# A graph network's first layer: three buffers instead of two, and the third bf16 part made on GpSimd

**Trace summary.** The page is one execution under the profiler, slowest core; times in us unless marked ns, Lnnn a source line. Parts: engine busy times, 40 slices in busy tenths (PEclk is TensorE's granted clock), DMA queues, the critical chain, the costliest instruction groups (busy, mean ns, idle before and its releaser), DMA issues. The chain is left out here.

```text
span 4960.6 us, 70656 instructions
## 1 busy us (share of the span) xinstructions
PE 2699.0 (54%) x21110; PEld 1687.9 (34%) x21110; DVE 3842.2 (77%) x9123; ACT 2601.7 (52%) x5276; POOL 3257.2 (66%) x3388
## 2 busy tenths in 40 slices
PE   7777766676667766663998333333333333333333
PEld 7644444444444444442888111111111111111113
DVE  8999888888888988884998276666776666766664
ACT  4166666566656666661222455555555555555552
POOL 0057777777777777777200677777777777777773
PEclk9555555555555555555666655555555555555555
DMA  5222222222222222224875534444444444444431
GB/s 60 64 80 88 88 87 88 77 88 87 88 77 88 88 88 78 87 72 107 171 155 90 112 109 127 127 127 123 120 120 127 127 127 117 119 127 128 127 94 36
DMA packets 691470, 507.85 MB, mean 102 GB/s; under 512 B 588445, under 2 KB 605213, under 8 KB 691108
## 3 DMA queue, kind: packets, MB, share of 16 engines
q1 hardware_dynamic: 573012, 246.99, 21.1%
q0 software_dynamic: 108736, 196.93, 13.1%
q10 hardware_dynamic: 9360, 59.56, 3.1%
HBM read 289.96 MB, written 213.26 MB: 101 GB/s over the span
## 5 line engine op out<-in xcount | busy, mean ns | idle before, releaser
L625 POOL DMA_INDIRECT records<-rec,place x1612 | 1550.8, 962 | 747.3 <-issue 463.5
L1398 POOL DMA_INDIRECT got_a<-kv_table,idx_a x1612 | 1526.2, 947 | 502.3 <-issue 486.9
L861 DVE SCALAR_TENSOR_TENSOR same_before<-p_src,src_f,before 128x128 bf16<-128x128 f32 x1612 | 774.3, 534 | 0.0
L1563 DVE TENSOR_TENSOR prod<-got_a,wide 128x1664 f32<-128x1664 f32 x62 | 117.0, 1888 | 591.6 <-DMA got_a<-kv_table,idx_a 591.6
L668 PE MATMUL p_src<-fields,select 3*128 3x512 bf16 x434 | 248.3, 572 | 561.5 <-DVE same_before L861 561.1
L1419 PE MATMUL p_z<-attr_t,w_t 128*128 128x512 f32 x248 | 219.0, 987 | 608.1 <-ACT soft L1463 608.1
L1423 PE MATMUL p_a<-relu,w_t 128*128 128x512 f32 x248 | 229.0, 1027 | 503.7 <-DVE relu L1547 315.2
L643 PE MATMUL p_look<-table_low,lo_hot_t 128*128 128x98 bf16 x1612 | 410.1, 281 | 0.0
L643 PE MATMUL p_look<-table_rest,lo_hot_t 128*128 128x98 bf16 x1612 | 409.6, 280 | 0.0
L643 PE MATMUL p_look<-table,lo_hot_t 128*128 128x98 bf16 x1612 | 402.3, 278 | 0.0
L731 ACT ACTIVATE h_gated<-p_h,gate_s 128x64 f32<-128x64 f32 x1586 | 372.3, 315 | 40.7 <-ACT gate_s L725 1.7
(11 more groups left out here) (371 smaller groups left out, 8148.8 us busy)
## 6 DMA issues: line engine op xcount, KB each, us to landing
sums<-packed_a ACTq DMA_DIRECT2D x62, 936.0 KB, 3.9
q_starts<-zero_q SPq DMA_DIRECT2D x62, 884.0 KB
rec_r<-records SPq DMA_DIRECT2D x124, 442.0 KB, 5.1
qin<-q_starts SPq DMA_DIRECT2D x62, 884.0 KB, 7.1
attr_a<-records SPq DMA_DIRECT2D x62, 442.0 KB, 5.0
records<-rec,place POOLq DMA_INDIRECT x1612
got_a<-kv_table,idx_a POOLq DMA_INDIRECT x1612
stage<-in_edge_attr SPq DMA_DIRECT2D x61, 416.0 KB, 3.9
```

The source lines that it names most:

```text
L625: nc.gpsimd.indirect_dma_start(k.records, bass.IndirectOffsetOnAxis(ap=place[b][:, t:t + 1], axis=0), rec[b][:, t, :], None).then_inc(s_se ...
L861: last = v.scalar_tensor_tensor(same_before[:, first:first + j + 1, :].rearrange("p g e -> p (g e)"), p_src[:, 0:(j + 1) * P], k.src_f[:, ...
L1398: nc.gpsimd.indirect_dma_start(got[b][:, t, :], None, k.kv_table, bass.IndirectOffsetOnAxis(ap=idx[b][:, t:t + 1], axis=0)).then_inc(s_got ...
```

**Old kernel.**

| what | value |
|---|---|
| time, median of 3 executions | 4964.63 us (4963.8 to 4966.23) |
| the profiled execution | 4962.35 us, span 4960.6 us |
| the stage: first `rel` to the last matmul's copy out | about 2312.7 to 2712.9 us |
| mean granted TensorE clock, 2500 to 2680 us | 0.69 of full speed |
| VectorE busy, 2500 to 2680 us | 172.3 of 180 us |
| TensorE busy in the same stretch | 161.6 of 180 us |
| DMA in the same stretch | 76% of 16 engines, 150 GB/s |
| ScalarE's cast `high`, one | 1.58 us |
| VectorE's `rel`, one | 0.2 us |
| a load of `rec`, issue to landing | 5.1 us median, two transfers per chunk |

**Computes.**

```python
head = entity_emb[edge_index[0]]
tail = entity_emb[edge_index[1]]
head_rel = jnp.concatenate([head, relation_emb[edge_type]], axis=-1)
neighbor_emb = jax.nn.sigmoid(head_rel @ att_w + att_b) * tail
aggr_emb = jax.ops.segment_sum(neighbor_emb, edge_index[0], num_segments=N_ENTITIES)
return jnp.tanh(aggr_emb @ W_w.T + W_b)
```

**Change tried.** All chunk buffers (`rec`, `rel`, `lo`, `high`, `rest`, `low`) exist three times; `rec` keeps only the 68 words that are loaded. The subtraction that makes `low` moves from VectorE to GpSimd. GpSimd issues one gather into `second` after each of the first 48 of them, where it issued all 48 at the start. Waits on earlier chunks reach three chunks back. `s_split` becomes one semaphore per buffer.

```diff
+    B = 3
-        rec = [tile(f"rec_r{b}", [P, T, REC]) for b in range(2)]
+        rec = [tile(f"rec_r{b}", [P, T, REC - DST]) for b in range(B)]
-        low = [tile(f"low{b}", [P, T, D], BF16) for b in range(2)]
+        low = [tile(f"low{b}", [P, T, D], BF16) for b in range(B)]
...
+        def lowest(eng, b, tiles):
+
+            mid = rest[b][:].rearrange("p t d -> p (t d)").bitcast(BF16).rearrange("p (t d e) -> p t d e", d=D, e=2)
+            return eng.tensor_tensor(low[b][:, 0:tiles, :], rest[b][:, 0:tiles, :], mid[:, 0:tiles, :, 1], ALU.subtract)
...
-                        wait(sp, s_rest, 2 * i + b - 1)
+                        wait(sp, s_rest, n - B + 1)
...
-                for h in range(SECOND):
+                def straddling(h):
                     nc.gpsimd.indirect_dma_start(
                         second[:, h, :], None, by_pair,
                         bass.IndirectOffsetOnAxis(ap=k.idx2[:, h + 1:h + 2], axis=0)).then_inc(s_second, 16)
...
                     if not slow:
-                        pool.sem_inc(k.s_passed, 1)
+                        for n in range(CHUNKS + SECONDS):
+                            pool.wait_ge(s_rest, n + 1)
+                            lowest(nc.gpsimd, n % B, T if n < CHUNKS else tiles2).then_inc(s_split[n % B], 1)
+                            if n < SECOND:
+                                straddling(n)
                         return
...
-                    pe.wait_ge(s_split, n + 1)
+                    pe.wait_ge(s_split[b], n // B + 1)
...
-                    wait(act, s_used, n - 1)
+                    wait(act, s_used, n - B + 1)
...
-                    wait(dve, s_used, n - 1)
+                    wait(dve, s_used, n - B + 1)
...
                     v.tensor_tensor(rest[b][:, 0:tiles, :], of[:, :, H0 - DST:REC - DST], high[b][:, 0:tiles, :], ALU.subtract).then_inc(s_rest, 1)
-                    dve.wait_ge(s_rest, n + 1)
-                    mid = rest[b][:].rearrange("p t d -> p (t d)").bitcast(BF16).rearrange("p (t d e) -> p t d e", d=D, e=2)
                     c.wait()
-                    v.tensor_tensor(low[b][:, 0:tiles, :], rest[b][:, 0:tiles, :], mid[:, 0:tiles, :, 1], ALU.subtract).then_inc(s_split, 1)
+                    if slow:
+                        dve.wait_ge(s_rest, n + 1)
+                        lowest(v, b, tiles).then_inc(s_split[b], 1)
```

More of the change, by code:

```diff
@@ L929, in relation_layer @@
         got = tile("got_r", [P, T, D])
[L930 to L933, removed]
-        low = [tile(f"low{b}", [P, T, D], BF16) for b in range(2)]
+        rel = [tile(f"rel{b}", [P, T], BF16) for b in range(B)]
+        lo = [tile(f"lo_r{b}", [P, P, T], BF16) for b in range(B)]
+        high = [tile(f"high{b}", [P, T, D], BF16) for b in range(B)]
+        rest = [tile(f"rest_r{b}", [P, T, D]) for b in range(B)]
+        low = [tile(f"low{b}", [P, T, D], BF16) for b in range(B)]
         acc = ctx.enter_context(nc.psum_tensor("acc", [P, 7 * 512], F32))
         zeros = tile("zeros_r", [1, 512], BF16)
-        s_zero, s_second, s_idx, s_got, s_in, s_high, s_rest, s_split, s_used, s_all, s_dve, s_passed, s_ends = (
-            sem(n + "_r") for n in ("s_zero", "s_second", "s_idx", "s_got", "s_in", "s_high", "s_rest", "s_split", "s_used",
+        s_zero, s_second, s_idx, s_got, s_in, s_high, s_rest, s_used, s_all, s_dve, s_passed, s_ends = (
+            sem(n + "_r") for n in ("s_zero", "s_second", "s_idx", "s_got", "s_in", "s_high", "s_rest", "s_used",
                                     "s_all", "s_dve", "s_passed", "s_ends"))
-        s_rec = [sem(f"s_rec_r{b}") for b in range(2)]
+        s_rec, s_split = ([sem(f"{n}{b}") for b in range(B)] for n in ("s_rec_r", "s_split_r"))
         records_v = k.records.rearrange("(n s p e) c -> n p s e c", s=TS, p=P, e=SUPER)
@@ L954, in second_rows @@
         def second_rows(m):
-            return second[:, m * S2:(m + 1) * S2, :].rearrange("p s (e c) -> p (s e) c", e=SUPER)
+            return second[:, m * S2:(m + 1) * S2, :].rearrange("p s (e c) -> p (s e) c", e=SUPER)[:, :, DST:REC]
+        def lowest(eng, b, tiles):
+            mid = rest[b][:].rearrange("p t d -> p (t d)").bitcast(BF16).rearrange("p (t d e) -> p t d e", d=D, e=2)
+            return eng.tensor_tensor(low[b][:, 0:tiles, :], rest[b][:, 0:tiles, :], mid[:, 0:tiles, :, 1], ALU.subtract)
         with nc.Block() as block:
@@ L961, in body @@
                 def body(i):
-                    for b in range(2):
-                        wait(sp, s_rest, 2 * i + b - 1)
+                    for n in (2 * i, 2 * i + 1):
+                        wait(sp, s_rest, n - B + 1)
                         for e in range(SUPER):
-                            sp.dma_start(rec[b][:].rearrange("p (s e) c -> p s e c", e=SUPER)[:, :, e, DST:REC],
-                                         records_v[bass.ds(i * 2 + b, 1), :, :, e, DST:REC].rearrange("n p s c -> (n p) s c")).then_inc(s_rec[b], 16)
+                            sp.dma_start(rec[n % B][:].rearrange("p (s e) c -> p s e c", e=SUPER)[:, :, e, :],
+                                         records_v[n:n + 1, :, :, e, DST:REC].rearrange("n p s c -> (n p) s c")).then_inc(s_rec[n % B], 16)
                 each(body)
@@ L994, in way @@
                     if not slow:
-                        pool.sem_inc(k.s_passed, 1)
+                        for n in range(CHUNKS + SECONDS):
[3 more added lines that the diff above has]
+                                straddling(n)
                         return
+                    for h in range(SECOND):
+                        straddling(h)
                     each(body)
@@ L1007, in _, with add @@
                     nc.tensor.matmul(acc[:, j * 512:(j + 1) * 512], zeros[:, 0:P], zeros[:], start=True, stop=True)
-                def add(n, b, tiles, to):
+                def add(n, tiles, to):
+                    b = n % B
                     pe.wait_ge(s_high, n + 1)
-                    pe.wait_ge(s_split, n + 1)
+                    pe.wait_ge(s_split[b], n // B + 1)
                     mid = rest[b][:].rearrange("p t d -> p (t d)").bitcast(BF16).rearrange("p (t d e) -> p t d e", d=D, e=2)
@@ L1028, in body @@
                     for b in range(2):
-                        add(2 * i + b, b, T, lambda j: bass.ds(block_at(b * TS + j), D))
+                        add(2 * i + b, T, lambda j: bass.ds(block_at(b * TS + j), D))
                 each(body)
@@ L1033, in _ @@
                 for m in range(SECONDS):
-                    add(CHUNKS + m, m % 2, tiles2, lambda j: slice((m * S2 + j + 1) * D, (m * S2 + j + 2) * D))
+                    add(CHUNKS + m, tiles2, lambda j: slice((m * S2 + j + 1) * D, (m * S2 + j + 2) * D))
                 pe.wait_ge(s_used, CHUNKS + SECONDS)
@@ L1039, in _, with copy @@
             def _(act):
-                def copy(n, b, of, tiles):
+                def copy(n, of, tiles):
                     act.wait_ge(s_in, n + 1)
-                    wait(act, s_used, n - 1)
-                    nc.scalar.copy(high[b][:, 0:tiles, :], of[:, :, H0:REC]).then_inc(s_high, 1)
+                    wait(act, s_used, n - B + 1)
+                    nc.scalar.copy(high[n % B][:, 0:tiles, :], of[:, :, H0 - DST:REC - DST]).then_inc(s_high, 1)
                 def body(i):
-                    for b in range(2):
-                        copy(2 * i + b, b, rec[b][:], T)
+                    for n in (2 * i, 2 * i + 1):
+                        copy(n, rec[n % B][:], T)
                 each(body)
                 for m in range(SECONDS):
-                    copy(CHUNKS + m, m % 2, second_rows(m), tiles2)
+                    copy(CHUNKS + m, second_rows(m), tiles2)
                 act.wait_ge(s_all, 1)
@@ L1060, in _, with split @@
                 v.memset(zeros[:], 0.0).then_inc(s_zero, 1)
-                def split(n, b, of, base, tiles, slow, arrived):
+                def split(n, of, base, tiles, slow, arrived):
+                    b = n % B
                     arrived()
@@ L1065, in split @@
                         wait(dve, s_got, SCATTERED * n if not isinstance(n, int) or n <= CHUNKS else SCATTERED * CHUNKS + 16 * tiles2 * (n - CHUNKS))
-                        v.tensor_copy(idx[:, 0:tiles], of[:, :, DST]).then_inc(s_idx, 1)
+                        v.tensor_copy(idx[:, 0:tiles], of[:, :, 0]).then_inc(s_idx, 1)
                         dve.wait_ge(s_got, SCATTERED * (n + 1) if not isinstance(n, int) or n < CHUNKS else SCATTERED * CHUNKS + 16 * tiles2 * (n - CHUNKS + 1))
-                        c.then(v.tensor_tensor(of[:, :, H0:REC], got[:, 0:tiles, :], bc(of[:, :, GATE], 2, D), ALU.mult))
-                    wait(dve, s_used, n - 1)
-                    c.mark(v.tensor_tensor(rel[b][:, 0:tiles].rearrange("p (s e) -> p s e", e=SUPER), of[:, :, SRC].rearrange("p (s e) -> p s e", e=SUPER),
+                        c.then(v.tensor_tensor(of[:, :, H0 - DST:REC - DST], got[:, 0:tiles, :], bc(of[:, :, GATE - DST], 2, D), ALU.mult))
```

(14 more changed lines are left out.)

**Effect.** Slower: a run takes 1.1% more time than it did.

| | before | after |
|---|---|---|
| time, median | 4964.22 us (4 executions) | 5020.73 us (4 executions) |
| ratio after to before | | 1.0114, 95% interval 1.0101 to 1.0127 |
| span of the profiled execution | 4960.6 us | 5019.2 us |
| last scatter of the sorting stage starts | 2300.3 us | 2320.2 us |
| last matmul of the changed stage starts | 2712.5 us | 2771.0 us |

The kernel became 56.5 us slower. In the profiled executions the difference is 58.6 us, and all but 0.1 us of it is there by the end of the changed stage. It has two parts. The time from the last scatter (an indirect write of the sorting stage) to the last matmul grew from 412.2 to 450.8 us, by 38.6 us; that is the changed stage, 66 chunks of which each takes about 0.59 us more. The other 19.9 us were there before the stage began: the sorting stage ahead of it, whose instructions the diff does not touch, ends later.

What follows compares the result with a forecast made beforehand. VectorE was taken to set the pace, serialized with GpSimd after the change: 3.77 + 3.7 + about 0.2, 7.65 us per chunk against 6.0. Over 66 chunks that adds some 108 us: 5072 us, 8 chances in 10 between 4965 and 5135.

Steps and rivals of the forecast that it cites:

- What bound the stage: Changed stage: VectorE's three long operations, 1.89, 1.88 and 1.89 us per chunk, set the pace; moving `low` leaves 3.97 us.
- That GpSimd would not work beside VectorE: Changed stage: `low` on GpSimd and VectorE's long operations exclude each other, as gathers stood until `lo` or `rest` ended.
- The size of GpSimd's pass: `low` on GpSimd, 1664 elements: estimated at 3.7 us, between 2.5 us and up to twice that.
- That the two engines' times simply add up: Each chunk, serialized: 3.77 us of long VectorE work, 3.7 us of `low`, about 0.2 us of hand-offs; 7.65 us.
- That the loss lies in the changed stage alone: Whole kernel: the only loss counted was the changed stage's 66 chunks, some 108 us.
- The way to the other side: Changed stage: passes overlap, TensorE binds at 5.4 us per chunk, about 4925 us; chance of faster by over 0.2%: 0.19.

**Why the prediction was right in direction and too large.**

**What bound the stage.** It said that VectorE's three long passes set the pace, and that taking `low` from it would leave 3.97 us. With `low` put back, and all else as changed, the kernel took 4959.13 us with a chunk of 5.95 us. With GpSimd filling `low` with zeros in place of the subtraction, a chunk in which VectorE waited for nothing took 3.95 us. Right.

**That GpSimd would not work beside VectorE.** It read this from gathers that had stood until VectorE's operation was over. This is the main cause of the outcome. In the changed kernel `lo`, VectorE's pass that makes the one-hot matrices from two operands in SBUF, grew from 1.89 to 4.53 us because it starts under GpSimd's 2.96 us pass and is held up by it. So VectorE got rid of a pass of 1.89 us and was held up for 2.64 us: a chunk without other waits went from 5.88 to 6.59 us, the mean chunk from 6.0 to 6.59, which over 66 chunks is about the stage's 38.6 us. With `rel` moved to PSUM, so that `lo` has one operand in SBUF, GpSimd's pass ran beside `lo`, which took 3.62 us with the pass and without it; a chunk took 5.68 us and the kernel 4962.59 us. With a GpSimd fill that reads nothing and lay beside `lo` for 1.28 us, `lo` stayed at 1.89 us. Right, and shown by both. The Trainium skill, SBUF — State Buffer, "Who interferes with whom", states this rule, with the exception for a GpSimd instruction that only writes; both runs agree. The Trainium skill, SBUF — State Buffer, "Summary: rules for kernel authors", says of two such instructions that the second one to issue blocks until the first finishes, and the trace agrees with that too: the pass is 2.96 us in every long chunk, and `lo` pays.

**The size of GpSimd's pass.** It was taken as 3.7 us, the middle of 2.5 to 4.9; it measured 2.96 us. It had been scaled from a pass of 0.294 us over 128 elements with one input, which left a factor of two open. This term was 0.74 us too large, 49 us over 66 chunks, and is the main reason why 108 us were forecast where the stage lost 38.6. The Trainium skill, GPSIMD Engine Reference, "3.1 Elementwise — side-by-side cycle accounting", gives 4497 ns for a sum of 2048 float32 elements, from which 3.65 us would be an estimate for 1664. The measured pass, float32 less bf16 into bf16, is quicker, and the measurement decides.

**That the two engines' times simply add up.** To GpSimd's pass it added 3.77 us of VectorE's two long passes and about 0.2 us, 3.97 us (with 3.7 us that makes 7.67 us, where it wrote 7.65). VectorE's share was sized well, as the 3.95 us beside the fill show. But only 6.59 less 2.96, 3.63 us, came on top of the pass: it starts while the short `rel` still runs and 0.18 us ahead of `lo`, so about 0.3 us of it cost VectorE nothing. This overlap was left out, and is some 21 us over the stage.

**That the loss lies in the changed stage alone.** The forecast added up what one stage's chunks would lose and put the rest of the program at nothing. This step failed. The sorting stage, with unchanged instructions, ended 19.9 us later, as its scatters grew from 959 to 967 ns in the median. One tiny subtraction on GpSimd put into the kernel before, behind all of these scatters, lengthened them in the same way (969 ns) and cost 29 us; with a GpSimd fill, or with `low` on VectorE, they stayed at 958 ns. So the measured 58.6 us between the two profiled spans are 38.6 us of exclusion and 19.9 us of longer scatters. Why a subtraction goes with longer scatters is open. That the measured loss comes to half of the 108 us forecast is luck in part: a third of it is this term, which the prediction did not have, and the mechanism it named gave 38.6 us.

**The way to the other side** was that the passes overlap and TensorE binds, with some 4925 us. It did not happen with the subtraction. With the fill in its place, which leaves the third part out of the sums, it did: VectorE waited for TensorE, and the kernel took 4932.08 us in its one execution.

**What to carry to other kernels.**

Before an elementwise pass goes from VectorE to GpSimd, look at what both read: where VectorE's passes have two operands in SBUF and GpSimd's reads SBUF, add the two durations instead of taking the longer. Then the move can pay only where GpSimd's pass holds VectorE up for less time than VectorE needed for it, and here it was 2.64 us against 1.89. A small second operand held in PSUM let them overlap, but it slowed the VectorE pass itself (1.89 to 3.62 us here), so it pays only where the hold that it removes is longer than what it adds (2.64 against 1.73 us). A transfer issued by GpSimd that becomes longer beside VectorE is a row from which this exclusion can be read before anything is built, and the difference of two spans should be split by stage, as part of it can lie where no line was changed.

**What the runs showed of the hardware that was not expected.**

A GpSimd subtraction that runs only later in the program, even a single one of 0.23 us, goes with indirect writes to HBM by GpSimd that take 967 to 969 ns in the median instead of 958 to 959, in three kernels each. The 49 indirect writes of a later stage changed in the same way (959 to 969 ns in the median in the changed kernel), while the 1612 indirect reads of the second layer did not (945 and 944 ns). A GpSimd fill does not have this effect. No run here shows the reason.

A gather that GpSimd issues under a VectorE pass with two operands in SBUF stands until that pass ends: it took 2.44 us in the changed kernel, where a gather alone takes 0.95. With one operand of that VectorE pass in PSUM the gather took 0.97 us, though the pass itself ran for 3.62 us.
